# Six buffers of weight tiles and their steps instead of four, in the up and gate stage of an eight-core layer kernel

**Profiler page.** The page is one execution under the profiler, slowest core; times in us unless marked ns, Lnnn a source line. Parts: engine busy times, 40 slices in busy tenths (PEclk is TensorE's granted clock), DMA queues, the critical chain, the costliest instruction groups (busy, mean ns, idle before and its releaser), DMA issues.

```text
span 2189.9 us, 27033 instructions; the slowest of 8 cores (2161.9 to 2189.9 us)
## 1 busy us (share of the span) xinstructions
PE 1909.5 (87%) x8960; PEld 681.4 (31%) x8960; DVE 1274.6 (58%) x1534; ACT 1473.7 (67%) x1571; POOL 521.3 (24%) x452
## 2 busy tenths in 40 slices
PE   5698999868888888877777899999999999999998
PEld 2343333334443344222112222222222222224443
DVE  4574877847777776388888488767623322202223
ACT  7562444324333333999999999999999999981000
POOL 0000001447666675021211022211112111210000
PEclk9899999889999999999999999999999999999999
DMA  6742211386666665255656389787745645512331
GB/s 165 228 127 72 79 63 54 104 270 210 181 186 199 193 192 164 88 182 182 217 178 226 122 252 297 236 273 209 216 89 183 192 146 178 164 44 68 116 116 63
DMA packets 155497, 357.09 MB, mean 163 GB/s; under 512 B 49886, under 2 KB 74466, under 8 KB 153058
## 3 DMA queue, kind: packets, MB, share of 16 engines
q1 hardware_dynamic: 136866, 300.55, 43.1%
q0 software_dynamic: 18496, 54.81, 9.2%
HBM read 208.24 MB, written 146.93 MB: 162 GB/s over the span
## 4 chain that ended last, share of the span: by engine, by line
ACT 50%; PE 26%; DMA 11%; DVE 8%; POOL 3%; issue 2%; SPq 0%; DVEq 0%; POOLq 0%; ACTq 0%
ACT pt L722 47%; PE P L617 8%; PE P L498 7%; PE P L476 4%; DMA wnat<-wg 3%; POOL wdq L410 3%; PE P L633 2%; DMA wnat<-wu 2%; DVE amx L925 2%; DVE wnat L880 2%; ACT gtmp L728 2%; DMA wnat<-wd 2%; DVE sE L871 2%; DMA v_scr<-vst 2%; PE P L559 2%
## 5 line engine op out<-in xcount | busy, mean ns | idle before, releaser
L722 ACT ACTIVATE pt<-P,scbc 128x1024 bf16<-128x1024 f32 x1024 | 1051.0, 1419 | 0.7 <-PE P L574 0.7
L572 PE MATMUL P<-ktq 64*128 64x512 bf16 x1024 | 381.9, 373 | 126.7 <-ACT pt L722 51.8
L598 PE MATMUL P<-pt,vpair 128*128 128x512 bf16 x1024 | 398.9, 390 | 0.5 <-ACT pt L722 0.4
L574 PE MATMUL P<-ktq 64*128 64x512 bf16 x1024 | 396.6, 388 | 0.0
L600 PE MATMUL P<-pt,vpair 128*128 128x512 bf16 x1024 | 388.6, 379 | 0.0
L559 PE MATMUL P<-x_q,wT 128*128 128x512 bf16 x1536 | 354.3, 388 | 0.0
L572 PEld LDWEIGHTS P<-ktq 64*128 64x128 bf16 x1024 | 95.0, 93 | 603.0 <-issue 603.0
L702 ACT ACTIVATE eb<-P 128x1024 f32<-128x1024 f32 x96 | 98.4, 1025 | 251.8 <-PE P L559 217.2
L1060 DVE COPY ev<-P 128x1024 f32<-128x1024 f32 x32 | 39.2, 1224 | 286.1 <-PE P L600 286.1
L559 PEld LDWEIGHTS P<-x_q,wT 128*128 128x128 bf16 x1536 | 150.6, 100 | 172.7 <-issue 14.6
L402 POOL TENSOR_TENSOR wnat<-wnat,sFx 128x1024 f32<-128x1024 f32 x72 | 137.5, 1910 | 209.4 <-DVE sFx L875 208.7
(11 more groups left out here) (103 smaller groups left out, 2187.7 us busy)
## 6 DMA issues: line engine op xcount, KB each, us to landing
gin<-t_scr SPq DMA_DIRECT2D x96, 512.0 KB, 7.7
up_scr<-eb SPq DMA_DIRECT2D x48, 512.0 KB, 5.0
gate_scr<-eb SPq DMA_DIRECT2D x48, 512.0 KB, 4.0
gin<-gate_scr SPq DMA_DIRECT2D x48, 512.0 KB, 4.6
t_scr<-gout SPq DMA_DIRECT2D x48, 512.0 KB, 2.9
gout<-up_scr SPq DMA_DIRECT2D x48, 512.0 KB, 8.8
t_scr<-gtmp SPq DMA_DIRECT2D x48, 512.0 KB, 5.8
v_scr<-vst SPq DMA_DIRECT2D x32, 384.0 KB, 4.1
```

What stands on the lines that cost most here:

```text
L572: pe.matmul(sc[:, 0:QB], b[0:64, j * 128:(j + 1) * 128], b[0:64, q0:q0 + QB], start=True, stop=True, tile_position=(0, 0))
L574: pe.matmul(sc[:, QB:2 * QB], b[64:128, j * 128:(j + 1) * 128], b[64:128, q0:q0 + QB], start=True, stop=True, tile_position=(64, 0)).then_ ...
L598: pe.matmul(acc[:, 0:QB], vb[:, j, 0:128], pt[j % 4][:, 0:QB], start=(j == 0), stop=(j == NK - 1))
L722: act.activation(pt[j % 4], (P0, P1)[j % 2], AF.Exp, bias=scbc[:, 8 + pp:9 + pp], scale=0.125)._wait_ge(S_("score_pe"), g + 1) \
```

**Timings so far.**

| What | Value |
|---|---|
| time, median of 3 | 2185.36 us |
| time, lowest to highest | 2185.14 to 2231.7 us |
| the profiled execution's own time | 2191.03 us |
| its span (slowest core, core 3) | 2189.9 us |
| spans of the 8 cores | 2161.9 to 2189.9 us |
| TensorE busy (share of the span) | 1909.5 us (87%) |
| ScalarE busy | 1473.7 us (67%) |
| VectorE busy | 1274.6 us (58%) |
| GpSimd busy | 521.3 us (24%) |
| ScalarE exponentials in the chain that ended last (L722) | 47% |
| loads of weight tiles in that chain (wg, wu, wd) | 3%, 2%, 2% |

**Computes.**

```python
x = act_qdq(layernorm(x))                    # x: 4 batches of 4096 tokens, 1024 features
up = act_qdq(x @ lpbq_dequant(w_up).T)       # w_up, w_gate: [3072, 1024] f32
gate = act_qdq(x @ lpbq_dequant(w_gate).T)
gate = act_qdq(gate * fixed_qdq_u16(sigmoid(gate)))
g = silu(act_qdq(gate * up) @ lpbq_dequant(w_down).T)
y = x_in + attention(layernorm(x_in)) * g    # 16 heads of 64

def lpbq_dequant(w):                         # blocks of 32 along the row
    s = maximum(max(abs(block)) / 7, 1e-12)
    return clip(round(block / s), -8, 7) * s
```

**Modification.** The weight tiles and their steps get six buffers instead of four. Buffers 4 and 5 lie on the memory of `xqf` and of two `sq` tiles, so the first loads into them wait for `xq_made` and `norm_pe`; from then on `load(q + 6)` follows `back(q)`. VectorE takes two of its first three `dq_next` calls inside the key stage, and `dq_next(2)` behind it. `scale`, `back`, `dq_step` and `dq_round` change only in their indices (`q % 6` for `q % 4`).

```diff
--- before.py
+++ after.py
@@ -100,8 +100,8 @@
     epst = sb("epst", [128, 1], F32)
     scal = sb("scal", [1, 64], F32)
     scbc = sb("scbc", [128, 24], F32)
-    sE = sb("sE", [128, 128], F32)
-    sFx = sb("sFx", [128, 128], F32)
+    sE = sb("sE", [128, 192], F32)
+    sFx = sb("sFx", [128, 192], F32)
     mrow = sb("mrow", [1, 256], F32)
@@ -131,7 +131,8 @@
     xqf = at("xqf", [128, 1024], F32, o3 + 28672)
     x_q = at("x_q", [128, ND, TOK], BF16, o1)
 
-    wnat = [at(f"wnat{i}", [128, 1024], F32, o4 + i * 4096) for i in range(4)]
+    wnat = [at(f"wnat{i}", [128, 1024], F32, o) for i, o in
+            enumerate((o4, o4 + 4096, o4 + 8192, o4 + 12288, o3 + 28672, o3 + 22528))]
     wdq = [at(f"wdq{i}", [128, 1024], BF16, o4 + 16384 + i * 2048) for i in range(3)]
     eb = [at(f"eb{i}", [128, 1024], F32, o3 + i * 4096) for i in range(4)]
     wT = [at(f"wT{i}", [128, ND, 128], BF16, o3 + 16384 + i * 2048) for i in range(3)]
@@ -158,8 +159,8 @@
 
     ps = lambda n: nc.alloc_psum_tensor(n, [128, 1024], F32).ap()
     P0, P1, P2, P3 = ps("P0"), ps("P1"), ps("P2"), ps("P3")
-    sEb = [sE[:, 32 * i:32 * i + 32] for i in range(4)]
-    sFb = [sFx[:, 32 * i:32 * i + 32] for i in range(4)]
+    sEb = [sE[:, 32 * i:32 * i + 32] for i in range(6)]
+    sFb = [sFx[:, 32 * i:32 * i + 32] for i in range(6)]
 
 
     made = {}
@@ -393,35 +394,40 @@
 
 
         def load(q):
-            if q >= 4:
-                pool.wait_ge(S_("dq_back"), q - 3)
-            pool.dma_start(wnat[q % 4], wsrc(q)).then_inc(S_(f"dq_in{q % 4}"), 16)
+            if q >= 6:
+                pool.wait_ge(S_("dq_back"), q - 5)
+            pool.dma_start(wnat[q % 6], wsrc(q)).then_inc(S_(f"dq_in{q % 6}"), 16)
 
...
         pool.wait_ge(S_("v_pe"), NT)
         for q in range(4):
             load(q)
+        pool.wait_ge(S_("xq_made"), 48)
+        load(4)
         scale(0)
         scale(1)
         for q in range(NQ_W):
             if q + 2 < NQ_W:
                 scale(q + 2)
             back(q)
-            if q + 4 < NQ_W:
-                load(q + 4)
+            if q + 6 < NQ_W:
+                load(q + 6)
+            if q == 1:
+                pool.wait_ge(S_("norm_pe"), NU)
+                load(5)
@@ -867,17 +873,17 @@
 
 
...
         def dq_next(q):
@@ -909,8 +915,8 @@
                 xs_scale()
             if NU - 10 <= u < NU - 7:
                 dq_step(u - NU + 10)
-            if u in (NU - 6, NU - 4, NU - 2):
-                dq_next((u - NU + 6) // 2)
+            if u in (NU - 5, NU - 2):
+                dq_next((u - NU + 5) // 3)
         norm_red(NGR - 1)
         dve.tensor_reduce(nkq[0:16, 12:13].unsqueeze(2), nkq[0:16, 0:8].unsqueeze(1), AX.X, ALU.max) \
             ._wait_ge(S_("norm_red"), NGR).then_inc(S_("bound_dve"), 1)
@@ -925,6 +931,7 @@
             dve.tensor_reduce(amx[:, n:n + 1].unsqueeze(2), eb[n % 4].unsqueeze(1), AX.X, ALU.max,
                               apply_absolute_value=True).then_inc(S_("gu_max"), 1)
 
+        dq_next(2)
         q = 3
         for k in range(NUG):
             if k >= 1:
```

More of the change, by code:

```diff
@@ L395, in load @@
         def load(q):
-            if q >= 4:
-                pool.wait_ge(S_("dq_back"), q - 3)
-            pool.dma_start(wnat[q % 4], wsrc(q)).then_inc(S_(f"dq_in{q % 4}"), 16)
+            if q >= 6:
+                pool.wait_ge(S_("dq_back"), q - 5)
+            pool.dma_start(wnat[q % 6], wsrc(q)).then_inc(S_(f"dq_in{q % 6}"), 16)
         def scale(q):
             pool.wait_ge(S_("dq_inv"), q + 1)
-            pool.tensor_tensor(blk3(wnat[q % 4], 32), blk3(wnat[q % 4], 32),
-                               sFb[q % 4].unsqueeze(2).broadcast_to((128, 32, 32)), ALU.mult) \
+            pool.tensor_tensor(blk3(wnat[q % 6], 32), blk3(wnat[q % 6], 32),
+                               sFb[q % 6].unsqueeze(2).broadcast_to((128, 32, 32)), ALU.mult) \
                 .then_inc(S_("dq_scaled"), 1)
@@ L409, in back @@
                 pool.wait_ge(S_("wtr_pe"), q - 2)
-            pool.tensor_tensor(blk3(wdq[q % 3], 32), blk3(wnat[q % 4], 32),
-                               sEb[q % 4].unsqueeze(2).broadcast_to((128, 32, 32)), ALU.mult) \
+            pool.tensor_tensor(blk3(wdq[q % 3], 32), blk3(wnat[q % 6], 32),
+                               sEb[q % 6].unsqueeze(2).broadcast_to((128, 32, 32)), ALU.mult) \
                 .then_inc(S_("dq_back"), 1)
@@ L869, in dq_step @@
         def dq_step(q):
-            dve.wait_ge(S_(f"dq_in{q % 4}"), 16 * (q // 4 + 1))
-            dve.tensor_reduce(sEb[q % 4].unsqueeze(2), blk3(wnat[q % 4], 32), AX.X, ALU.max,
+            dve.wait_ge(S_(f"dq_in{q % 6}"), 16 * (q // 6 + 1))
+            dve.tensor_reduce(sEb[q % 6].unsqueeze(2), blk3(wnat[q % 6], 32), AX.X, ALU.max,
                               apply_absolute_value=True).then_inc(S_("dq_amax"), 1)
-            dve.tensor_scalar(sEb[q % 4], sEb[q % 4], 1.0 / 7.0, 1e-12, ALU.mult, ALU.max) \
+            dve.tensor_scalar(sEb[q % 6], sEb[q % 6], 1.0 / 7.0, 1e-12, ALU.mult, ALU.max) \
                 ._wait_ge(S_("dq_amax"), q + 1).then_inc(S_("dq_half"), 1)
-            dve.reciprocal(sFb[q % 4], sEb[q % 4])._wait_ge(S_("dq_half"), q + 1) \
+            dve.reciprocal(sFb[q % 6], sEb[q % 6])._wait_ge(S_("dq_half"), q + 1) \
                 .then_inc(S_("dq_inv"), 1)
@@ L879, in dq_round @@
             dve.wait_ge(S_("dq_scaled"), q + 1)
-            dve.tensor_scalar(wnat[q % 4], wnat[q % 4], C_RNE, C_RNE, ALU.add, ALU.subtract) \
+            dve.tensor_scalar(wnat[q % 6], wnat[q % 6], C_RNE, C_RNE, ALU.add, ALU.subtract) \
                 .then_inc(S_("dq_rounded"), 1)
```

**After the run.** The kernel now needs 1.6% less time.

The changed kernel takes 2147.6 us (median of 4, 2146.6 to 2148.7). Against the kernel before the ratio is 0.9836, 95% interval 0.9817 to 0.9855. That is 1.6% less: some 36 us of 2185.4. The time is 11 us above the 2137 us that were forecast and inside the range of 2124 to 2164 us; but "faster by over 2%", to which the forecast gave 0.57, did not come.

What follows compares the result with a forecast made beforehand. The prediction took the loop through four buffers to bound up and gate, with TensorE the limit afterwards: 2185 us less 50 (62 idle less 12 kept), with a loss of 2 at the start, gives 2137 us, between 2124 and 2164.

Steps and rivals of the forecast that it cites:

- faster by over 2%: Whole kernel: the outcome class given chance 0.57, against 0.41 for within 2% and 0.02 for slower.
- this mechanism: Up and gate stage: six buffers start loads earlier, so VectorE's 107 us of waiting for loads should vanish.
- the lead of two: Weight tile loads: each starts two tiles earlier, some 11 us, twice the landing time of 5.2 us.
- the term for the idle time that stays: Up and gate, 466 to 881 us: 12 of TensorE's 62 us idle stay as jitter, saving about 50 us.
- The strongest other way: Up and gate: engines hold one another up, half of 62 us returns, 2155 us; within 2% had chance 0.41.
- The load into the sixth buffer: End of key stage: this load waits for it and may hold VectorE a few microseconds, mostly beneath another stall.
- The stall at the start of the stage: From 417 to 466 us: TensorE idles 21 us while ScalarE waits for a store; more buffers don't touch it.

**Why the forecast was right in kind and too high in size.**

**The main cause of the gain is shown.** The six buffers took away VectorE's waits for the loads of weight tiles: 100 us in a stretch of 375 us before, none after, while a load still takes 5.0 us to land. With five buffers in place of six the stage was as short (423.2 against 423.9 us), and no wait for a load was left. The forecast had this mechanism: each load starts earlier by more than the wait. One buffer would have been enough; the forecast counted the lead of two, which was not needed.

**The step that failed** is the term for the idle time that stays. The forecast took VectorE's and GpSimd's busy times without the waits (308 and 304 us) as what they need, found both below TensorE's 353 us, and kept 12 us of idle TensorE for jitter. Measured, TensorE's idle time in the stage behind 466 us fell from 62 us only to 30 (341.9 us busy of 372); 26.4 us of that were waits for dequantised tiles. GpSimd's need held (274.5 us busy and 32.6 us ahead of its issues, 307 us). VectorE's was not fixed: it was busy for 359 of 375 us. When VectorE no longer paused for loads, its `tensor_scalar` instructions fell in with GpSimd's products and were held by them: the rounding went from 1460 to 1805 ns in the mean, the product over 32 steps from 263 to 997 ns. GpSimd then waited 0.77 us a tile for the held rounding, in a closed loop of 5.77 us a tile.

**That this loop took the rest is shown**, not argued. With six buffers and only VectorE's order changed, rounding before the maxima, the same instructions ran with a rounding of 635 ns, TensorE had no wait for a tile and was busy in every microsecond from 466 to 800, and the ratio to the kernel before was 0.9685 (0.9649 to 0.9721) where the buffers alone gave 0.9836. The strongest other way that the forecast named was that the engines hold one another up in their fixed orders, VectorE and GpSimd slow each other, and only half of the 62 us comes back, for 2155 us. That is what happened to the idle time, 32 of 62 us; it had been treated as a risk instead of being read from the rows. In the kernel before, one shape of rounding already ran from 682 to 2242 ns, and that spread was the sign (L880, 466 to 880 us; ns min/median/max):

```profile
L880 DVE TENSOR_SCALAR wnat<-wnat x64: 682/1617/2242, 466.3 to 872.5; 128x1024 f32<-128x1024 f32 x64
```

**TensorE's busy time was no floor either, and here the forecast had luck.** It added up idle time alone and held that at most 62 us could come back. But for the same work TensorE was busy for 353 us behind 466 us before and for 342 after. These 11 us, which no term of the forecast had, made good more than half of the 18 us of idle time that it had missed, and so the total came out only 11 us off. With the new order as well, the two changes gave 3.15% of 2185.4 us, 69 us, more than all the idle time. Before, TensorE was busy for 317 us of 375 with 480 transposes, 8 to a tile, so 5.28 us a tile; in the changed kernel it was 5.20 (343 us, 528 transposes), and with six buffers and the rounding first 5.08.

A part of this is the clock. In the kernel before, 32 products behind a pause of 2.15 us took 8.49 us, the first of them 0.43 us apart (512 columns, so the lower clock level of 1.2 GHz), while 32 products elsewhere, 0.22 us apart, took 7.07 us (start, length; L540 are the transposes, L559 the products):

```profile
567.60 0.91 PE L540 MATMUL P<-ident,wdq 128*128 128x128 bf16 x8 [2.15 <-POOL wdq L410]
568.30 8.49 PE L559 MATMUL P<-x_q,wT 128*128 128x512 bf16 x32
...
704.30 0.61 PE L540 MATMUL P<-ident,wdq 128*128 128x128 bf16 x8 [1.72 <-POOL wdq L410]
704.74 7.07 PE L559 MATMUL P<-x_q,wT 128*128 128x512 bf16 x32
```

The granted clock was 0.95 of full speed between 560 and 660 us there, and 1.00 between 560 and 800 us with six buffers and the rounding first, where TensorE never paused. A pause does not always bring slow products: the one of 1.72 us at 704 us did not. The clock is not the whole difference either, since the changed kernel, with a granted clock of 1.00 from 466 to 841 us, still took 5.20 us a tile. How much each part makes is open.

**The remaining steps held.** The load into the sixth buffer, for which 2 us had been set aside, had VectorE wait 0.99 us at the end of the key stage, and the stage's first product came no later for it (at 403 to 414 us on the eight cores, 404 to 418 before). The lead of two tiles was put at 11 us; at the pace of the kernel before, 64 tiles in 415 us, it is 13, which changes nothing. The stall at the start of the stage, up to 466 us, stayed as forecast: TensorE was busy for 26.5 of its 49 us, against 28.2 before. Behind the stage little changed: from the table load ahead of the exponentials to the end of the span it is 1307 us before (882.6 to 2189.9) and 1306 us after (839.7 to 2145.5).

Two causes shared the time, and they don't simply add. The buffers alone gave 1.6%, the order alone 1.0%, and both 3.15%, more than the sum. With the order alone, four buffers still leave 1.98 us of load wait per tile. Not tried was five buffers with the rounding first.

**What to carry to other kernels.**

When a wait is taken away, the engines meet in a new phase: before summing busy times to find the next limit, look at the spread of one instruction on one shape. A minimum of 682 ns and a maximum of 2242 ns say that it is sometimes held, and that the mean need not stay. Where VectorE and GpSimd work on the same tiles by turns, place VectorE's `tensor_scalar` in the gaps in which GpSimd issues its loads, and its reductions beside GpSimd's products. Count buffers by the wait that is left: here one more started each load a tile (5.8 us) earlier, against waits of 1.73 us a tile, and that was enough; a second one bought nothing.

**What the runs showed of the hardware.**

- A `tensor_scalar` on as little as 128x32 elements, 182 ns when free, took 0.99 us beside a GpSimd product of 1.91 us, ending 0.04 us behind it. Held, that small instruction took VectorE longer than the rounding of 1024 columns does when free (635 ns). It stayed at 1010 ns in the mean with six buffers and the rounding first, where TensorE had no wait for a tile.
- In the changed kernel GpSimd was idle for 0.56 us ahead of each issue of a load (32 us for 57 issues from 466 to 800 us), and the issue took 0.59 us: 1.15 us of a 5.77 us turn. That is the gap into which the rounding fits.
- The rounding in that gap is not always free for GpSimd. With six buffers and the rounding first, an issue at 570.63 us took 0.87 us beside a rounding from 570.75 to 571.38 us, and with four buffers and the rounding first `scale` took 2.15 us in the median, where it took 1.90 before.
